# Two x tiles, a half-sized f32 weight tile, paired bf16 weight tiles and one ternary tile in an 8-core transformer block

## The edit

xf becomes a pair of 128 x 512 tiles, with a semaphore each; load j waits for what read load j-2. wkf shrinks to half (128 x 1024): the f32 weights come in two loads, each subtracted by itself into half of wkl, and each load waits for the subtraction before it. wkh and wkl become pairs, so the load of bf16 weights waits for the matmuls of two steps before. tw1n becomes one tile: VectorE's write waits for the transposes of the block just before it.

```diff
--- before.py
+++ after.py
...
@@ -274,7 +274,7 @@
     trec, cm_trec = sb("trec", [128, 32], F32)
     trat, cm_trat = sb("trat", [128, 2048], BF16)
     tga, cm_tga = sb("tga", [128, 2048], BF16)
-    tw1n = Ring("tw1n", [128, 2048], BF16, 2); cm_tw1n = tw1n
+    tw1n, cm_tw1n = sb("tw1n", [128, 2048], BF16)
     tw1t, cm_tw1t = sb("tw1t", [128, 16 * 128], BF16)
     ps_ta, cm_pta = psum("ps_ta", [128, 1024], BF16)
     ps_tb, cm_ptb = psum("ps_tb", [128, 1024], BF16)
@@ -334,9 +334,9 @@
                       ALU.mult).then_inc(s_tv.sem, 1)
                 em.ts(tga[:], trat[:], 0.5, ALU.is_gt)
                 em.stt(tga[:], trat[:], -0.5, tga[:], ALU.is_ge, ALU.add)
-                if i >= 2:
-                    e.wait_ge(s_tpm.sem, 16 * (i - 1))
-                em.stt(tw1n[i % 2].rearrange("p (g o) -> p g o", o=64),
+                if i >= 1:
+                    e.wait_ge(s_tpm.sem, 16 * i)
+                em.stt(tw1n[:].rearrange("p (g o) -> p g o", o=64),
                        tga[:].rearrange("p (g o) -> p g o", o=64), -1.0, sb_,
                        ALU.add, ALU.mult).then_inc(s_tv.sem, 1)
                 self.iv += 1
@@ -351,7 +351,7 @@
                     if it >= 2:
                         e.wait_ge(s_tse.sem, it - 1)
                     e.transpose(pst[:, 0:128],
-                                tw1n[i % 2][:, t * 128:(t + 1) * 128],
+                                tw1n[:, t * 128:(t + 1) * 128],
                                 idnb[:]).then_inc(s_tpm.sem, 1)
                 self.ipe += 1
 
@@ -414,7 +414,7 @@
 
     xnph, cm_xnph = sb("xnph", [128, NKC * OWN], BF16)
     xnpl, cm_xnpl = sb("xnpl", [128, NKC * OWN], BF16)
-    xf_t, cm_xf = sb("xf", [128, OWN], F32)
+    xf = Pair("xf", [128, 512], F32); cm_xf = xf
     sqb, cm_sqb = sb("sqb", [128, OWN], F32)
     lnhl, cm_lnhl = sb("lnhl", [1, 2048], BF16)
     statf, cm_statf = sb("statf", [1, 1536], F32)
...
@@ -435,25 +434,28 @@
 
     @block.sync
     def _(e):
+        def wait_consumers(j):
+            qi, r = divmod(j, 2 * NKC)
+            p, kc = divmod(r, NKC)
+            if p == 0:
+                e.wait_ge(s_sq.sem, qi * NKC + kc + 1)
+                e.wait_ge(s_stat.sem, qi * (NKC + 1) + kc + 1)
+            else:
+                e.wait_ge(s_lnv.sem, qi * (2 + NKC) + 2 + kc + 1)
+
+        j = 0
         for qi in range(NQ):
             tern.pump_sync(e, 6)
             for p in range(2):
                 for kc in range(NKC):
-                    if p == 0 and kc == 0:
-                        if qi > 0:
-                            e.wait_ge(s_lnv.sem, qi * (2 + NKC))
-                    elif p == 0:
-                        e.wait_ge(s_sq.sem, qi * NKC + kc)
-                        e.wait_ge(s_stat.sem, qi * (NKC + 1) + kc)
-                    elif p == 1 and kc == 0:
-                        e.wait_ge(s_sq.sem, (qi + 1) * NKC)
-                        e.wait_ge(s_stat.sem, qi * (NKC + 1) + NKC)
-                    else:
-                        e.wait_ge(s_lnv.sem, qi * (2 + NKC) + 2 + kc)
-                    e.dma_start(out=xf[:, 0:512],
+                    if j >= 2:
+                        wait_consumers(j - 2)
+                    e.dma_start(out=xf[j % 2],
                                 in_=xT[kc * 128:(kc + 1) * 128, q_cols(qi)]
-                                ).then_inc(s_ldx.sem, 16)
-    s_ldx.n = NQ * 2 * NKC * 16
+                                ).then_inc(s_ldx[j % 2].sem, 16)
+                    j += 1
+    s_ldx[0].n = NQ * NKC * 16
+    s_ldx[1].n = NQ * NKC * 16
 
     @block.scalar
     def _(e):
@@ -462,10 +464,11 @@
             tern.pump_scalar(e, em, 6)
             base = qi * 2 * NKC
             for kc in range(NKC):
-                e.wait_ge(s_ldx.sem, 16 * (base + kc + 1))
+                j_ = base + kc
+                e.wait_ge(s_ldx[j_ % 2].sem, 16 * (j_ // 2 + 1))
                 if kc >= 1:
                     e.wait_ge(s_stat.sem, qi * (NKC + 1) + kc)
-                em.act(sqb[:, 0:512], xf[:, 0:512],
+                em.act(sqb[:, 0:512], xf[(qi * 2 * NKC + kc) % 2],
                        ACT.Square).then_inc(s_sq.sem, 1)
             e.wait_ge(s_lnv.sem, qi * (2 + NKC) + 1)
             em.act(stat_t, stat_v, ACT.Sqrt,
@@ -479,7 +482,7 @@
             tern.pump_tensor(e, 6)
             for kc in range(NKC):
                 e.wait_ge(s_sq.sem, qi * NKC + kc + 1)
-                e.matmul(ps_sx[0:1, :], onesf[:], xf[:, 0:512],
+                e.matmul(ps_sx[0:1, :], onesf[:], xf[(qi * 2 * NKC + kc) % 2],
                          start=(kc == 0), stop=(kc == NKC - 1))
                 e.matmul(ps_sxx[0:1, :], onesf[:], sqb[:, 0:512],
                          start=(kc == 0),
@@ -524,8 +527,10 @@
             xdl = [xnl, xnpl][h]
             c0 = qq * 512
             for kc in range(NKC):
-                e.wait_ge(s_ldx.sem, 16 * ((qi * 2 + 1) * NKC + kc + 1))
-                em.tt(xnf[:, 0:512], xf[:, 0:512], ps_rb[:], ALU.mult)
+                j_ = (qi * 2 + 1) * NKC + kc
+                e.wait_ge(s_ldx[j_ % 2].sem, 16 * (j_ // 2 + 1))
+                em.tt(xnf[:, 0:512], xf[((qi * 2 + 1) * NKC + kc) % 2],
+                      ps_rb[:], ALU.mult)
                 em.tt(xnf[:, 0:512], xnf[:, 0:512], ps_mrb[:], ALU.subtract)
                 em.copy(xdh[:, kc * OWN + c0:kc * OWN + c0 + 512],
                         xnf[:, 0:512])
@@ -549,9 +554,9 @@
     free(cm_psx, cm_psxx, cm_prb, cm_pmrb)
     free(cm_xf, cm_sqb, cm_lnhl, cm_statf)
 
-    wkf, cm_wkf = sb("wkf", [128, NKC * 128], F32)
-    wkh, cm_wkh = sb("wkh", [128, NKC * 128], BF16)
-    wkl, cm_wkl = sb("wkl", [128, NKC * 128], BF16)
+    wkf, cm_wkf = sb("wkf", [128, 1024], F32)
+    wkh = Pair("wkh", [128, NKC * 128], BF16); cm_wkh = wkh
+    wkl = Pair("wkl", [128, NKC * 128], BF16); cm_wkl = wkl
     kvf, cm_kvf = sb("kvf", [128, 1024], F32)
     ktt, cm_ktt = sb("ktt", [128, NKC * 128], F32)
     vpt, cm_vpt = sb("vpt", [128, NKC * 4 * E], F32)
@@ -571,16 +576,18 @@
             tern.pump_sync(e, 6)
             for which in range(2):
                 iw = 2 * grp + which
-                if iw >= 1:
-                    e.wait_ge(s_wkvs.sem, iw)
                 base = C + which * C + grp * 128
-                e.dma_start(out=wkf[:].rearrange(
-                    "p (kc q) -> p kc q", kc=NKC),
-                    in_=wqT[:, base:base + 128].rearrange(
-                        "(kc p) q -> p kc q", p=128)
-                    ).then_inc(s_wkv[iw % 2].sem, 16)
-    s_wkv[0].n = NGRP * 16
-    s_wkv[1].n = NGRP * 16
+                for hf in range(2):
+                    if iw or hf:
+                        e.wait_ge(s_wkvs.sem, 2 * iw + hf)
+                    e.dma_start(out=wkf[:].rearrange(
+                        "p (kc q) -> p kc q", kc=8),
+                        in_=wqT[hf * 1024:(hf + 1) * 1024,
+                                base:base + 128].rearrange(
+                            "(kc p) q -> p kc q", p=128)
+                        ).then_inc(s_wkv[iw % 2].sem, 16)
+    s_wkv[0].n = NGRP * 32
+    s_wkv[1].n = NGRP * 32
 
     @block.gpsimd
     def _(e):
@@ -589,10 +596,10 @@
             tern.pump_gpsimd(e, 6)
             for which in range(2):
                 iw = 2 * grp + which
-                if iw >= 1:
-                    e.wait_ge(s_kvmm.sem, 2 * iw)
+                if iw >= 2:
+                    e.wait_ge(s_kvmm.sem, 2 * (iw - 1))
                 base = C + which * C + grp * 128
-                e.dma_start(out=wkh[:].rearrange(
+                e.dma_start(out=wkh[iw % 2][:].rearrange(
                     "p (kc q) -> p kc q", kc=NKC),
                     in_=wqT[:, base:base + 128].rearrange(
                         "(kc p) q -> p kc q", p=128)
@@ -607,12 +614,14 @@
             tern.pump_vector(e, em, 6)
             for which in range(2):
                 iw = 2 * grp + which
-                e.wait_ge(s_wkv[iw % 2].sem, 16 * (iw // 2 + 1))
                 e.wait_ge(s_wkvb[iw % 2].sem, 16 * (iw // 2 + 1))
-                if iw >= 1:
-                    e.wait_ge(s_kvmm.sem, 2 * iw)
-                em.tt(wkl[:], wkf[:], wkh[:],
-                      ALU.subtract).then_inc(s_wkvs.sem, 1)
+                if iw >= 2:
+                    e.wait_ge(s_kvmm.sem, 2 * (iw - 1))
+                for hf in range(2):
+                    e.wait_ge(s_wkv[iw % 2].sem, 16 * (2 * (iw // 2) + hf + 1))
+                    em.tt(wkl[iw % 2][:, hf * 1024:(hf + 1) * 1024], wkf[:],
+                          wkh[iw % 2][:, hf * 1024:(hf + 1) * 1024],
+                          ALU.subtract).then_inc(s_wkvs.sem, 1)
                 for tt in range(NKC):
                     e.wait_ge(s_tpmm.sem, iw * NKC + tt + 1)
                     pst = [ps_tp0, ps_tp1][tt % 2]
@@ -634,7 +643,7 @@
                 ins = em.copy(ncol[32 * j:32 * j + 32, grp * 4 + j:grp * 4 + j + 1],
                               ps[0:32, E * j + D:E * j + E])
```

(11 more changed lines are left out.)

## The program it belongs to

```python
def reference(x, w_qkv, w_proj, b_proj, W_fc, W_proj):      # x: 4 x 2048 x 2048
    xn = _layernorm(x, axis=-1)
    return x + attn(xn) + ffn(xn)

# attn: 64 heads of 32, linear attention
    q = relu(to_heads(q)); k = relu(to_heads(k)); v = to_heads(v)
    v_pad = jnp.pad(v, ..., constant_values=1.0)
    vk = jnp.einsum('bhen,bhdn->bhed', v_pad, k)
    out = jnp.einsum('bhed,bhdn->bhen', vk, q)
    out = out[:, :, :-1] / (out[:, :, -1:] + EPS)
    return out @ w_proj.T + b_proj

# ffn: ternary weights, one scale for each 64 weights
    w1 = _ternary_weight(W_fc, 64)
    h = jnp.square(relu(x @ w1.T))
    return _rms_norm(h) @ _ternary_weight(W_proj, 64).T
```

## Baseline

| | |
|---|---|
| time before, two runs | 8052.79 and 8576.53 us, median 8314.66 us |
| time of the profiled execution | 8097.68 us |
| span of its slowest core (core 1) | 8096.1 us |
| spans of the other cores | 8017.9 to 8091.1 us |
| TensorE matmul busy | 5287.5 us (65%) |
| VectorE busy | 2518.5 us (31%) |
| normalisation quarters, 174 to 1290 us | TensorE 305.7, VectorE 380.7 us busy, granted clock 0.56 |
| key/value groups, 1370 to 4650 us | TensorE 2124.3, VectorE 1189.7 us busy, granted clock 0.72 |
| matmuls of one group, 2043 to 2101 and 2101 to 2165 us | TensorE 49.8 and 55.9 us busy, granted clock 0.88 and 0.87 |
| queries, feed-forward, projection, from 4650 us | TensorE 2775.9 us busy, granted clock 0.92 |

### Its profile

One profiled execution on the slowest core, in us unless ns is written; L12 is line 12 of the kernel. 1 busy time (PEld: TensorE's weight loads), 2 busy tenths in 40 slices (PEclk: granted clock), 3 DMA queues, 4 the chain that ended last, 5 costly groups with the idle time before them and its releaser, 6 DMA issues.

```text
span 8096.1 us, 66654 instructions; the slowest of 8 cores (8017.9 to 8096.1 us)
## 1 busy us (share of the span) xinstructions
PE 5287.5 (65%) x22772; PEld 2190.8 (27%) x22772; DVE 2518.5 (31%) x2933; ACT 986.8 (12%) x2733; POOL 197.3 (2%) x260
## 2 busy tenths in 40 slices
PE   3242232667666666666666775898887857888887
PEld 1000001223222222222222331333333312333333
DVE  7234324333333333333333125111113242111112
ACT  3011011111111111111111001011110001101000
POOL 0000000000000000000000000000000100000001
PEclk9555555666777777777777886999999978999998
DMA  4122112222222222222222251223226722323237
GB/s 84 36 53 59 38 47 61 47 42 38 47 47 47 47 47 47 47 47 47 47 47 46 52 93 31 58 60 63 59 59 128 130 39 47 68 58 68 58 74 129
DMA packets 1236007, 474.21 MB, mean 59 GB/s; under 512 B 1000032, under 2 KB 1196768, under 8 KB 1235680
## 3 DMA queue, kind: packets, MB, share of 16 engines
q1 hardware_dynamic: 750304, 276.97, 14.0%
q0 software_dynamic: 219136, 125.85, 11.6%
q10 hardware_dynamic: 266240, 67.13, 4.0%
HBM read 511.81 MB, written 75.50 MB: 73 GB/s over the span
## 4 chain that ended last, share of the span: by engine, by line
PE 53%; DVE 17%; DMA 12%; DVEq 10%; issue 4%; ACT 3%; ACTq 0%; POOL 0%; SPq 0%; POOLq 0%
PE ps_kv L659 18%; DVEq L51 10%; PE ps_fp L982 6%; PE ps_fp L984 6%; PE ps_fc L960 5%; PE ps_fc L961 5%; DMA xf<-xT 5%; DVE trat L79 3%; DMA wph<-wpT 3%; DVE ffnr L79 2%; PE ps_ms L967 2%; DMA wkf<-wqT 1%; PE ps_sx L482 1%; PE ps_sxx L484 1%; DVE nrm L102 1%
## 5 line engine op out<-in xcount | busy, mean ns | idle before, releaser
L353 PE MATMUL ps_ta<-idnb,tw1n 128*128 128x128 bf16 x1024 | 269.8, 263 | 1318.2 <-DVE tw1n L85 1096.7
L982 PE MATMUL ps_fp<-gh,w2r 128*128 128x512 bf16 x2048 | 778.9, 380 | 211.6 <-DVE ffnr L79 211.6
L960 PE MATMUL ps_fc<-xnh,w1r 128*128 128x512 bf16 x2048 | 778.1, 380 | 14.7 <-DMA w1r<-w1s 14.7
L984 PE MATMUL ps_fp<-gl,w2r 128*128 128x512 bf16 x2048 | 778.9, 380 | 0.0
L961 PE MATMUL ps_fc<-xnl,w1r 128*128 128x512 bf16 x2048 | 778.0, 380 | 0.0
L79 DVE TENSOR_TENSOR ffnr<-ffnr,ps_fp 128x512 f32<-128x512 f32 x256 | 176.0, 687 | 1114.8 <-PE ps_fp L984 1102.3
L353 PEld LDWEIGHTS ps_ta<-idnb,tw1n 128*128 128x128 bf16 x1024 | 106.6, 104 | 1483.9 <-issue 1483.9
L659 PE MATMUL ps_kv<-xnh,wkh 128*128 128x512 bf16 x1024 | 342.5, 420 | 232.6 <-DVE wkl L79 232.6
L64 ACT COPY tw1t<-ps_ta 128x128 bf16<-128x128 bf16 x1024 | 272.5, 266 | 1356.3 <-PE ps_tb L353 1104.3
L79 DVE TENSOR_TENSOR gl<-ggf,gh 128x512 bf16<-128x512 f32 x128 | 88.6, 692 | 824.6 <-ACT gg L96 824.6
L659 PE MATMUL ps_kv<-xnph,wkh 128*128 128x512 bf16 x1024 | 314.4, 390 | 40.8 <-ACT kvf L64 20.5
(11 more groups left out here) (120 smaller groups left out, 6115.2 us busy)
## 6 DMA issues: line engine op xcount, KB each, us to landing
w1r<-w1s SPq DMA_DIRECT2D x128, 512.0 KB, 4.2
w2r<-w2s ACTq DMA_DIRECT2D x256, 256.0 KB, 3.7
twb<-wfn POOLq DMA_DIRECT2D x64, 512.0 KB, 5.6
w1s<-tw1t SPq DMA_DIRECT2D x64, 512.0 KB, 3.8
xf<-xT SPq DMA_DIRECT2D x128, 256.0 KB, 2.8
wkf<-wqT SPq DMA_DIRECT2D x32, 1024.0 KB, 7.2
twb<-w2n POOLq DMA_DIRECT2D x64, 512.0 KB, 5.4
w2s<-tw1t SPq DMA_DIRECT2D x64, 512.0 KB, 3.8
```

The costliest lines, as they stand in the source:

```text
L353: e.transpose(pst[:, 0:128], tw1n[i % 2][:, t * 128:(t + 1) * 128], idnb[:]).then_inc(s_tpm.sem, 1)
L960: e.matmul(ps_fc[m % 4][:], w, xhk, start=(kc == 0), stop=False)
L982: e.matmul(psf[:], w, gh[:, gsl], start=(khl == 0), stop=False)
L984: ins = e.matmul(psf[:], w, gl[:, gsl], start=False, stop=(khl == 7))
```

## Timing with the edit

Change in run time: -3.0%.

The changed kernel is 3% faster: the ratio of its time to that of the kernel before is 0.9698, 95% interval 0.9672 to 0.9723. The profiled execution took 7837.11 us (8097.68 before). The median of all its 13 runs is 8013.9 us, and of 10 runs of the kernel before 8349.61 us; these medians hold many runs in which the cores of one or both dies had a lower granted clock, the ratio leaves those out, and the changed kernel's others lie between 7809.87 and 7837.11 us.

What follows compares the result with a forecast made beforehand. The prediction took loads in line with work, through one buffer, as the bound. Normalisation's 362 us less and key/value's 105 more gave 257 off some 8075, or 7818; a possible clock rise made it 7790 us, range 7690 to 7880.

Steps and rivals of the forecast that it cites:

- both terms: Normalisation quarters 362 us less, key/value groups 105 us more, together 257 us less.
- The main cause, the paired x tile: In both normalisation passes one xf buffer puts the load in line with work; two tiles save 362 us.
- The normalisation's term: Both normalisation passes, 64 steps of each: 64 x 2.9 + 64 x 2.75 = 362 us less.
- a step of 4.5 us for 7.4: Normalisation's first pass: with two xf tiles, square, sums and handshakes bound a step, about 4.5 us instead of 7.4.
- a possibility: Normalisation's first pass: denser work may also raise the clock, so 7790 us was said instead of 7818.
- the sum: Whole kernel: 362 - 105 = 257 us off some 8075, or 7818 us.
- the second pass: Normalisation's second pass: load plus own work shared between two tiles, 2.95 us a step instead of 5.7.
- The half-sized f32 weight tile: Key/value stage: wkf halves load in line, 2.2 us more for the keys and 4.3 for the values.
- The step that failed: Key/value stage, values: the second wkh tile removes only VectorE's 0.67 us wait, as transposes cover the rest.
- key/value term: Key/value stage: the change costs time, 105 us more over 16 groups.
- The single ternary tile: Ternary blocks: the single tw1n costs nothing visible, as the transposes end before its next write.
- The rival: Key/value matmuls: longer pauses drop the clock from 0.88 to about 0.75, 290 us more, about 8110; slower given 0.01.

## Review

### Why the prediction came to the right gain by luck, and was wrong about the time

The prediction took 362 us off for the normalisation, added 105 us for the key/value groups, and came to 257 us less. The traces show 259 us less between the profiled executions (means over eight cores): 437.5 less for the normalisation and 180.3 more for the key/value groups. That agreement is luck: both terms were short by 75 us.

**The main cause, the paired x tile, was named and holds.** With one tile the load stood in line with the work that used it. With two, the normalisation stage fell from 1115.4 to 677.9 us. With the x pair kept and the rest of the change undone the kernel ran at 0.944 of the time before, so this alone is more than the whole gain.

**The normalisation's term was too small because of the clock.** In the first pass of a quarter ScalarE squares a tile of x and TensorE sums it over the channels. The forecast was a step of 4.5 us for 7.4. The trace has a step of 4.47 us, but in the first quarter only twice: then a column sum of two matmuls went from 1.9 to 1.02 us, and the average step of the whole stage was 3.18 us. Before, TensorE worked some 3.5 us and then sat idle for 3.8 in each step; the granted clock over the first quarter's first pass was 0.69, and 245 of the stage's 256 column-sum matmuls took over 0.9 us each. In the changed kernel the pauses between steps of the first quarter were 0.9 to 2.1 us, the granted clock from 188 to 222 us was 1.00, and 218 of the 256 took under 0.6 us. The prediction named this as a possibility and gave it 28 us, outside the sum; over 60 steps (15 for each pass), 1.3 us a step is 79 us. The Trainium skill, page "TensorE: Matmul & The Clock Gate", section "HAM oscillation — how this bites in real kernels", describes the same pattern: waits for loads inside a loop throttle TensorE again at each turn. The trace agrees: with a pause of 3.8 us for the load in each step nearly all of these matmuls ran at the lower clock's speed, and with short pauses at the higher.

For the second pass, which scales the tiles, 2.95 us was forecast for 5.7; the stage shows 2.95 for 5.87, which is 10 us more. Against that, the forecast counted 64 steps of each pass where the trace has 60, some 23 us too many.

**The half-sized f32 weight tile was priced about right.** For the values the forecast was 4.3 us more for each group, because the second half of the f32 weights can be loaded only after the first has been subtracted. From the keys' subtraction to the values' it is 56.76 us with the x pair alone and 61.05 with the full change: 4.3. With the f32 tile at full size again it fell to 56.45. (Such times are means over groups 2 to 16 on the slowest core.) A half was put at 4.4 us and landed in a median of 4.1. One bound of that estimate was misread, as 2.98 us is VectorE's wait for an x tile, whose load itself landed in 2.8. For the keys the forecast was 2.2 us more, and it was 2.2 to 2.8: the step from the end of VectorE's ternary work to the keys' subtraction fell from 22.01 to 19.82 us with the f32 tile at full size, and from 20.73 to 17.93 where the second bf16 load was held back as well.

**The step that failed is that a second bf16 weight tile only removes a wait of 0.67 us.** That wait did go, but the tile also lets two bf16 loads be issued back to back, in the middle of the ternary blocks. There they delay a store of transposed ternary weights in each of the 16 groups: these stores took 6.8 to 13.1 us, against 3.8 to 5.3 beside a single such load in the kernel before. ScalarE must wait for that store before it can refill the tile that is stored, and TensorE and VectorE wait behind it. In the 12.6 us around a store that took 12.40 us the GpSimd queue's packets take 91.8% of the DMA engines' time and the store's queue 22.1%:

```profile
q0 software_dynamic: 3503, 1.38, 91.8%
q1 hardware_dynamic: 2064, 0.52, 22.1%
```

The columns are packets, MB and the time that the packets took, as a share of 16 engines' time; packets overlap, so the two come to over 100%. q0, GpSimd's queue, also carries a load of ternary weights there. The Trainium skill, page "DMA: Bandwidth & Descriptors", section "Queues, rings and completion order", says that each DMA engine goes round the queues that have work, a packet at a time. The trace agrees in so far as both queues' packets run in the same 12.6 us and this store of 512 KB took 12.4 us, where the median was 3.8 in the kernel before; in which order the engines took the packets isn't shown. With the second bf16 load held back until the key matmuls, the ternary part of a group fell from 69.33 to 65.31 us, the keys' step from 22.01 to 20.73, and the profiled execution from 7837.11 to 7734.83 us. So the late store cost 5.6 us a group, or 89 us over 16, which the sum had at nothing: that is what its key/value term was short of. With that load held back and the f32 tile at full size, a group took 203.76 us against 216.06, the same as the 203.74 with the x pair alone: the two causes are the whole loss.

**The single ternary tile is free, as forecast, though the profile puts a wait on it.** VectorE waits 6.48 us before the write below, up to 6.97 before others, and 72.8 us in all:

```profile
1800.85 2.29 DVE L85 SCALAR_TENSOR_TENSOR tw1n<-tga,tscl 128x2048 bf16<-128x2048 bf16 x1 [6.48 <-PE ps_tb L353]
```

But this is the late store seen from further off: with two ternary tiles the group took 215.84 us for 216.06, and with one tile and both causes of loss undone 203.76, where the kernel with two tiles and only the x pair took 203.74.

**The time itself lay outside the range.** 7690 to 7880 us was forecast, from a base of some 8075 us. The sum's 7818 us is 0.968 of that base and the final 7790 is 0.965, near the measured 0.9698, and the profiled execution took 7837.11 us; but the median of all 13 runs is 8013.9 us. The base was mis-sized for that number: the two times known of the kernel before, 8052.79 and 8576.53 us, had a median of 8314.66, and 8075 is what the lower one and the profiled execution (8097.68) average to. Set against that median, 7790 us would have been 6.3% less, twice the 3.0% that was measured.

The rival, key/value matmuls slowed by a lower clock, did not come: the costliest row of those matmuls in the profile took 411 ns each after and 420 before, and the rest of a group after the values' subtraction took 63.67 us, no more than 63.88 with the x pair alone.

### What to carry to other kernels

A second buffer for a load that stands in line with its use is worth its bytes where load and work are of like length, and more if TensorE's clock had been falling in the gaps. Paying for a buffer by halving another one whose load used to be early turns a hidden transfer into two that are waited for. Each buffer that comes free earlier also starts its load earlier: ask what the DMA engines are doing at that time, and hold the load back to a quiet stretch if it has time to spare.

### What the runs showed of the hardware

Transfers of one core delay each other by far more than their median tells: the ternary store's median time to landing was 3.8 us before and 4.0 after, its longest 5.3 and 13.1. The second load beside it is what counts: 16 stores beside one bf16 load took 3.8 to 5.3 us, 16 beside two took 6.8 to 13.1. A half-sized load was dear: 1024 KB landed in a median of 7.2 us, 512 KB in 4.1, 256 KB (with longer rows) in 2.8. And a mean granted clock is not the clock that the work had: in a first pass with a mean of 0.69 the first sum's matmuls took a median of 1.03 us, and 0.59 at a granted clock of 1.00.
